# Top-k of 1024 scores in eight rows of 128, with the candidates gathered into one row, in a latent-attention kernel

## The diff under test

The scores are made as eight rows of 128, by eight accumulating products with a weight block that has one non-zero column. The four rounds of eight maxima run on the eight rows at once (`top`), and the 8 x 32 candidates are copied by a DMA into one row of 256 (`cand`). Four rounds there find the 32 largest of all (`pick`); where a candidate is not among them, `need` turns it into a value that no score has. A second DMA puts the candidates back into eight rows (`back`), and four replacements mark the kept ones in the scores (`kept`). The marks are transposed (`keep`), and their running count is made by a product with a triangle and seven with ones, summed in PSUM (`rank`). The one-hot tile is written by one comparison in place of eight. The order of the ramp and of the slot, the heads at which the selected branch's steps stand (SELECTED), and the late places are new.

```diff
@@ -84,7 +84,9 @@
         cs2=sb("cs2", [ROPE, 2, KEEP]), iota=sb("iota", [P, KEEP]), one1=sb("one1", [P, 1]), ysum=sb("ysum", [P, 2]),
         gl=sb("gl", [P, 3]), ge=sb("ge", [P, 3]), gx=sb("gx", [P, 3]), gate=sb("gate", [P, 3]),
         gm=sb("gm", [P, 1]), gs=sb("gs", [P, 1]), gr=sb("gr", [P, 1]), scale=sb("scale", [P, 1]),
-        top=sb("top", [P, 4, 8]), rkn=sb("rkn", [P, KT]), hot=sb("hot", [P, KT, KEEP]), selT=sb("selT", [P, KEEP]))
+        wimp=sb("wimp", [P, 2 * KT - 1]), score=sb("score", [KT, P]), best=sb("best", [KT, KEEP]),
+        top=sb("top", [1, 4, 8]), needles=sb("needles", [KT, KEEP]), kept=sb("kept", [KT, P]), keptT=sb("keptT", [P, KT]),
+        tri=sb("tri", [P, P]), rkn=sb("rkn", [P, KT]), hot=sb("hot", [P, KT, KEEP]), selT=sb("selT", [P, KEEP]))
 
 
 def prepare(nc, ins, K, late, ps, S):
@@ -247,6 +249,10 @@
             for name in ("wkh", "wkl"):
                 pool.memset(K[name][:, H * QK:].bitcast(F32), 0.0).then_inc(S("wk_end"), 1)
             pool.memset(late["one1"][:], 1.0).then_inc(S("one1"), 1)
+            pool.memset(late["tri"][:], 1.0).then_inc(S("tri"), 1)
+            pool.wait_ge(S("tri"), 1)
+            pool.affine_select(out=late["tri"][:], in_=late["tri"][:], pattern=[[1, P]], compare_op=ALU.is_ge, fill=0.0, base=0,
+                               channel_multiplier=-1).then_inc(S("tri"), 1)
 
             pool.wait_ge(S("wkh"), 1)
             pool.tensor_tensor(K["wkl"][:, 0:H * QK], wk[:], K["wkh"][:, 0:H * QK].bitcast(F32), ALU.subtract).then_inc(S("wkl"), 1)
@@ -254,8 +260,14 @@
                 keys = slice(BANK * c, BANK * (c + 1))
                 pool.wait_ge(S("yTh"), c + 1)
                 pool.tensor_tensor(K["yTl"][:, keys], yT[:, keys], K["yTh"][:, keys].bitcast(F32), ALU.subtract).then_inc(S("yTl"), 1)
+            pool.memset(late["wimp"][:], 0.0).then_inc(S("importance_cleared"), 1)
+            pool.wait_ge(S("importance_cleared"), 1)
+            pool.wait_ge(S("small_loaded"), SMALL)
+            pool.tensor_copy(late["wimp"][:, KT - 1:KT], wlat[:, QL + LAT:QL + LAT + 1]).then_inc(S("importance_placed"), 1)
             pool.wait_ge(S("rrms"), 1)
             pool.tensor_tensor(K["cN"][:], z[:, :, 0:KVL], rrms[:, 0:KT].unsqueeze(2).to_broadcast([P, KT, KVL]), ALU.mult).then_inc(S("cN"), 1)
+            pool.wait_ge(S("weights_loaded"), WEIGHTS)
+            pool.tensor_scalar(late["iota"][:], late["iota"][:], 1.0, None, ALU.add).then_inc(S("counted"), 1)
 
         @block.scalar
         def _(act):
@@ -382,7 +394,7 @@
 NQX = 8
 AHEAD = 3
 KEYS_AHEAD = 2
-SELECTED = [5, 7, 10, 15]
+SELECTED = [3, 7, 9, 15]
 AFTER = 6
 
 
@@ -390,26 +402,27 @@
 
 
 SLOT = [
-    (-1, "S 7", 2), (-1, "b2m", 1), (-1, "W 2"), (0, "S 0", 0), (0, "S 1", 2), (1, "mx 0 0", 0), (1, "kh"), (2, "q", 1), (-3, "wp"), (-1, "b2t", 0),
-    (2, "qr"), (0, "S 2", 2), (1, "kl"), (-2, "b2p"), (1, "mx 0 2", 0), (-1, "fin"), (-1, "W 3"), (2, "qh"), (-1, "den", 1), (0, "S 3", 2),
-    (1, "mx 0 1", 0), (0, "S 4", 1), (1, "mx 1 2", 2), (2, "ql"), (0, "W 0"), (1, "mx 1 0", 0), (1, "mx 1 1", 2), (2, "k", 1), (0, "b2s", 0),
-    (1, "mt", 0), (0, "S 5", 2), (0, "W 1"), (0, "S 6", 0), (2, "kr"),
+    (-1, "S 6", 0), (-1, "S 7", 2), (1, "kl"), (-1, "b2m", 1), (-1, "W 2"), (0, "S 0", 0), (0, "S 1", 2), (1, "kh"), (1, "mx 0 0", 0), (2, "q", 1),
+    (-3, "wp"), (-1, "b2t", 0), (2, "qr"), (0, "S 2", 2), (1, "mx 0 2", 0), (2, "qh"), (-1, "W 3"), (-1, "den", 1), (0, "S 3", 2), (-1, "fin"),
+    (1, "mx 0 1", 0), (0, "S 4", 1), (1, "mx 1 2", 2), (0, "W 0"), (1, "mx 1 0", 0), (1, "mx 1 1", 2), (2, "k", 1), (2, "ql"), (0, "b2s", 0),
+    (-2, "b2p"), (1, "mt", 0), (0, "S 5", 2), (0, "W 1"), (2, "kr"),
 ]
 
 
 
 
 RAMP = [
-    ("ynT 0", 2), ("qr 0",), ("q 0", 0), ("ql 0",), ("imp 0", 2), ("top 0 0",), ("wvo 0", 0), ("k 0", 0), ("top 0 1",), ("top 0 2",), ("top 0 3",),
-    ("kept 0 0",), ("mx 0 0 0", 2), ("kept 0 1",), ("kr 0",), ("rank 0", 1), ("qh 0",), ("mx 0 0 1", 2), ("mx 0 0 2", 0), ("sel 0", 1), ("kh 0",),
-    ("mx 0 1 1", 2), ("selv 0", 0), ("mx 0 1 0", 2), ("mx 0 1 2", 0), ("q 1", 2), ("mt 0", 0), ("kl 0",), ("qh 1",), ("qr 1",), ("k 1", 0),
-    ("ql 1",), ("selk 0", 1), ("kr 1",), ("mx 1 0 0", 2), ("kh 1",), ("kl 1",), ("S 0 0", 1), ("S 0 1", 0), ("mx 1 0 2", 2), ("S 0 2", 1),
-    ("mx 1 1 2", 0), ("qr 2",), ("S 0 3", 2), ("q 2", 1), ("S 0 4", 0), ("mx 1 1 0", 2), ("mx 1 0 1", 0), ("S 0 5", 1), ("qh 2",), ("mx 1 1 1", 2),
-    ("k 2", 0), ("W 0 0",), ("ql 2",), ("mt 1", 1), ("S 0 6", 1), ("kh 2",), ("S 0 7", 2), ("W 0 1",), ("W 0 2",), ("kl 2",), ("kr 2",),
+    ("qr 0",), ("q 0", 1), ("ynT 0", 2), ("imp 0", 1), ("top 0 0",), ("top 0 1",), ("top 0 2",), ("ql 0",), ("wvo 0", 0), ("k 0", 0), ("top 0 3",),
+    ("cand 0",), ("pick 0 0",), ("pick 0 1",), ("pick 0 2",), ("pick 0 3",), ("need 0",), ("qh 0",), ("back 0",), ("kept 0 0",), ("kept 0 1",),
+    ("kept 0 2",), ("kept 0 3",), ("mx 0 0 0", 1), ("keep 0", 2), ("kr 0",), ("kh 0",), ("rank 0", 1), ("mx 0 0 1", 2), ("mx 0 0 2", 0),
+    ("sel 0", 1), ("mx 0 1 1", 2), ("selv 0", 0), ("mx 0 1 0", 1), ("mx 0 1 2", 0), ("q 1", 2), ("mt 0", 0), ("qh 1",), ("k 1", 0), ("selk 0", 1),
+    ("kl 0",), ("qr 1",), ("kh 1",), ("ql 1",), ("kr 1",), ("mx 1 0 0", 2), ("S 0 0", 1), ("kl 1",), ("S 0 1", 0), ("mx 1 0 2", 2), ("S 0 2", 1),
+    ("mx 1 1 2", 0), ("S 0 3", 2), ("qr 2",), ("q 2", 1), ("S 0 4", 0), ("mx 1 1 0", 2), ("mx 1 0 1", 0), ("ql 2",), ("qh 2",), ("W 0 0",),
+    ("S 0 5", 1), ("mx 1 1 1", 2), ("k 2", 0), ("kr 2",), ("S 0 6", 2), ("mt 1", 1), ("kh 2",), ("S 0 7", 1), ("kl 2",), ("W 0 1",), ("W 0 2",),
 ]
 
 LATE = [
-    (2, 25, "wps 0"), (1, 28, "gate 0", 0), (2, 25, "selw 0", 1), (1, 2, "selr 0"),
+    (3, 1, "wps 0"), (1, 27, "gate 0", 0), (2, 24, "selw 0", 1), (1, 1, "selr 0"),
 ]
 
 
@@ -467,8 +480,8 @@
         q1x = sb("q1x", [QK, NQ])
         qt = sb("qt", [ROPE, NQ])
         kx = sb("kx", [QK + 2, T])
-        ka = sb("ka", [P, T])
-        kt = sb("kt", [P, T])
+        ka = sb("ka", [ROPE, H * KEEP])
+        kt = sb("kt", [ROPE, T])
 
         qH = K["qH"]
         qL = [[sb(f"qL{a}{b}", [QK, NQ], F32R) for b in range(AHEAD)] for a in range(2)]
@@ -489,15 +502,17 @@
         sel_sum = sb("sel_sum", [P, QT * 4])
         sel_rec = sb("sel_rec", [P, QT * 4])
         sel_p = sel_w = sel_d
+        work, cand = (sel_d[0:KT, 0, :], sel_d[0:KT, 1, :]), sel_s[0:1, 0:KT * KEEP]
         sel_wT = sel_s
         LO, HI, BOTH = slice(0, HALF), slice(HALF, ROPE), slice(0, ROPE)
         cosT, sinT = K["cs"][BOTH, 0, :], K["cs"][BOTH, 1, :]
         ident, wq, wp, K2 = K["ident"], K["wq"], K["wp"], K["K2"]
 
-        ROW = slice(ROPE, ROPE + 1)
-        score, work, kept = ka[ROW, :], (kt[ROW, :], K["cs"][ROW, 0, :]), K["cs"][ROW, 1, :]
-        rank = work[0]
-        gate, one1, top, hot, selT = (late[n] for n in ("gate", "one1", "top", "hot", "selT"))
+        gate, one1, hot, selT = (late[n] for n in ("gate", "one1", "hot", "selT"))
+        score, best, top = (late[n] for n in ("score", "best", "top"))
+        needles, kept, keptT = (late[n] for n in ("needles", "kept", "keptT"))
+        left = [sb(f"left{n}", [1, KT * KEEP]) for n in range(2)]
+        needle = left[0]
         block = ctx.enter_context(nc.Block())
         full = [S(f"pair{k}_filled") for k in range(RING)]
         free = [S(f"pair{k}_read") for k in range(RING)]
@@ -525,8 +540,16 @@
             sp.dma_start(kx[QK:, :], ins["key_rows"]).then_inc(S("key_rows"), 16)
             before.clear(sp)
             each = -(-len(later) // (H - AFTER))
-            for u in range(H):
-
+            for step in STEPS:
+                op, u = step[0], step[1]
+                if op == "cand":
+                    sp.wait_ge(S("best_found"), 4)
+                    sp.dma_start(cand.rearrange("a (p n) -> a p n", p=KT), best[:]).then_inc(S("candidates"), 16)
+                elif op == "back":
+                    sp.wait_ge(S("needle"), 2)
+                    sp.dma_start(needles[:], needle[:].rearrange("a (p n) -> a p n", p=KT)).then_inc(S("needles"), 16)
+                if op != "mt":
+                    continue
                 wait_read(sp, "mt", u)
                 for a in range(2):
                     sp.dma_start(qH[a][u % AHEAD][QK:QK + 1, :].bitcast(F32).rearrange("a (j p) -> a j p", p=P),
@@ -623,8 +646,9 @@
                     mm.then_inc(full[k], 1)
                 elif op == "imp":
                     wait_read(pe, "ynT", 0)
-                    for c in range(2):
-                        mm = pe.matmul(A[ROW, c, :], late["wlat"][:, QL + LAT:QL + LAT + 1], late["ynT"][:, BANK * c:BANK * (c + 1)], start=True, stop=True)
+                    for i in range(KT):
+                        mm = pe.matmul(A[0:KT, 0, 0:P], late["wimp"][:, KT - 1 - i:2 * KT - 1 - i], late["ynT"][:, P * i:P * (i + 1)], start=(i == 0),
+                                       stop=(i == KT - 1))
                     mm.then_inc(full[k], 1)
                 elif op == "gate":
```

(71 more changed lines are left out.)

## The program it belongs to

```python
scores = (x @ w_imp)[..., 0]
_, idx = jax.lax.top_k(scores, KEEP)          # KEEP = 32
idx = jnp.sort(idx, axis=1)
sel = jnp.take_along_axis(x, idx[:, :, None], axis=1)
ks = (sel @ w_selk).reshape(B, KEEP, N_HEAD, NOPE + ROPE_D).transpose(0, 2, 1, 3)
vs = (sel @ w_selv).reshape(B, KEEP, N_HEAD, V_HEAD).transpose(0, 2, 1, 3)
ks = jnp.concatenate([ks[..., :NOPE], _rope(ks[..., NOPE:], cos, sin)], axis=-1)
...
a1 = _attn(q, k1, v1, causal=True)
a2 = _attn(q, ks, vs, causal=False)
a3 = _attn(q, kw, vw, causal=True)
out = g[:, 0] * a1 + g[:, 1] * a2 + g[:, 2] * a3
return out.transpose(0, 2, 1, 3).reshape(B, T, N_HEAD * V_HEAD) @ w_proj
```

## Baseline

| | |
|---|---|
| time, median of 3 runs | 509.43 us (507.89 to 511.32) |
| the profiled execution: its time | 509.85 us |
| its span on the slowest core | 506.9 us (cores 500.9 to 506.9) |
| mean granted TensorE clock of the cores | 0.932 to 0.949 |
| busy share: PE, DVE, ACT, POOL | 86%, 74%, 55%, 59% |
| PE busy in 60 to 70 us | 6.27 of 10 us, granted clock 0.50 |
| DVE busy in 60 to 70 us | 9.80 of 10 us |

### One profiled run, no edit

How to read it: one execution, slowest core, us unless ns; L and a number is a source line. 1 busy time by engine, 2 the same in 40 slices (tenths; PEclk the granted TensorE clock), 3 DMA queues, 4 the chain that set the end, 5 groups by cost and what they waited for, 6 DMA issues and landing times. The chain is left out here.

```text
span 506.9 us, 8130 instructions; the slowest of 8 cores (500.9 to 506.9 us)
## 1 busy us (share of the span) xinstructions
PE 433.9 (86%) x2709; PEld 314.6 (62%) x2709; DVE 375.3 (74%) x701; ACT 279.8 (55%) x580; POOL 297.7 (59%) x265
## 2 busy tenths in 40 slices
PE   1775288999999999999999999999988658897796
PEld 1533276866676775776777767777765324674486
DVE  6587977697878678778778688777522399959974
ACT  2555102465655655755746646746534347887964
POOL 1320211687888887887798788888878482004110
PEclk9997555799999999999999999999999887999998
DMA  7930000000000000134000000000000120000100
GB/s 161 240 88 2 1 0 0 1 1 1 2 0 2 1 2 1 22 91 132 7 6 1 5 5 4 6 6 1 5 7 1 52 52 1 2 1 21 32 1 16
DMA packets 14219, 12.44 MB, mean 25 GB/s; under 512 B 4726, under 2 KB 11904, under 8 KB 14116
## 3 DMA queue, kind: packets, MB, share of 16 engines
q1 hardware_dynamic: 12980, 11.35, 9.4%
q10 hardware_dynamic: 1200, 0.59, 0.5%
HBM read 10.38 MB, written 0.20 MB: 21 GB/s over the span
## 5 line engine op out<-in xcount | busy, mean ns | idle before, releaser
L807 POOL TENSOR_TENSOR psum<-psum,pr 128x712 f32<-128x712 f32 (+1 forms) x96 | 142.9, 1489 | 24.1 <-ACT pr L736 17.3
L841 DVE TENSOR_REDUCE mneg<-ps 128x1 f32<-128x768 f32 (+2 forms) x96 | 103.0, 1086 | 37.9 <-PE ps L570 37.6
L736 ACT ACTIVATE pr<-ps 128x712 f32<-128x712 f32 (+2 forms) x128 | 89.0, 695 | 65.8 <-PE ps L588 63.5
L586 PE MATMUL ps<-qL,kH 96*128 96x356 f32 (+1 forms) x128 | 48.5, 379 | 1.5 <-DVE kx L825 0.6
L788 POOL TENSOR_TENSOR kLw<-kx,kHw 96x1024 fp32r<-96x1024 f32 x16 | 38.7, 2418 | 16.9 <-ACT kHw L722 16.9
L604 PE MATMUL ps<-pr,V 128*32 128x356 f32 (+2 forms) x256 | 48.1, 440 | 0.0
L604 PE MATMUL ps<-pr,cN 128*32 128x356 f32 (+2 forms) x256 | 48.1, 440 | 0.0
L586 PEld LDWEIGHTS ps<-qL,kH 96*128 96x128 f32 x128 | 24.4, 191 | 30.2 <-issue 25.5
L588 PE MATMUL ps<-qH,kHw 98*128 98x356 f32 (+1 forms) x128 | 40.9, 319 | 0.0
L704 ACT ACTIVATE kx<-ps 32x1024 f32<-32x1024 f32 x16 | 16.3, 1017 | 44.4 <-PE ps L559 44.3
L588 PE MATMUL ps<-qH,kH 98*128 98x356 f32 (+1 forms) x128 | 40.6, 318 | 0.0
(11 more groups left out here) (269 smaller groups left out, 1147.7 us busy)
## 6 DMA issues: line engine op xcount, KB each, us to landing
wqkv<-in_w_qkv SPq DMA_DIRECT2D x1, 1536.0 KB
f_vO<-f_vN SPq DMA_DIRECT2D x10, 128.0 KB, 2.3
wk<-in_w_wink SPq DMA_DIRECT2D x1, 768.0 KB, 9.6
wselk<-in_w_selk SPq DMA_DIRECT2D x1, 768.0 KB, 6.5
w<-in_w SPq DMA_DIRECT2D x1, 682.0 KB
wq<-in_w_q SPq DMA_DIRECT2D x1, 576.0 KB, 11.2
x<-in_x SPq DMA_DIRECT2D x2, 256.0 KB, 5.8
x<-in_x ACTq DMA_DIRECT2D x2, 256.0 KB, 8.6
```

Source lines behind the costliest of these rows:

```text
L586: pe.matmul(o, kH[a][kb][0:QK, keys], qL[a][b][:, lo:], start=True, stop=False)
L736: act.activation(pr[(KT * u + i) % NPR][:, :, lo:], pair(k)[:, :, lo:NQ], ACT.Exp).then_inc(free[k], 1)
L807: pool.tensor_tensor(psum[u % 2][:, :, lo:], psum[u % 2][:, :, lo:], tile[:, :, lo:], ALU.add).then_inc(S("summed"), 1)
L841: dve.tensor_reduce(mneg[:, QT * a + j:QT * a + j + 1], pair(k)[:, :, 0:w], AX.XY, ALU.max, negate=True).then_inc(free[k], 1)
```

## On the chip

Run time went down by 0.89%.

The changed kernel takes 505.24 us (median of 16 runs, the kernel before 509.65 beside it). The ratio of the undisturbed runs is 0.9911, with a 95% interval of 0.9887 to 0.9935: 0.9% faster, about 4.5 us. Runs in which one die was held at a lower clock are left out of every ratio here.

A forecast was written before the change was run, and what follows sets the result against it. The prediction took VectorE's top-k chain to hold up the ramp, about 40 to 94 us, with TensorE at clock 0.5. It summed 4.3 + 2.2 - 1.5 = 5.0 us gained, giving 504.5 us, range 499.5 to 510.

The forecast's parts named there:

- its three outcomes: Whole kernel's time: faster by over 1% with chance 0.45, within 1% 0.42, slower by over 1% 0.13.
- The chain: VectorE in the ramp, from the score copy through the search: 19.1 us before, 14.8 us after, 4.3 us less.
- the seven passes over 128 elements: VectorE's search on the eight short rows in the ramp: about 0.35 us a pass, 2.5 us in all.
- the picks: Eight passes on VectorE over the gathered row of 256 in the ramp: 0.5 us each, 4.0 us in all.
- the thresholds: Small dependent steps on VectorE within the ramp's top-k: 1.0 us.
- the two hops: Two on-chip DMA copies within the ramp's top-k: 2.3 us each, the landing time of another on-chip copy, 4.6 us.
- the five passes that mark the kept scores: VectorE passes in the ramp's top-k over 128 elements per row: 1.8 us in all.
- the transpose and the copy behind it: A step of the ramp's top-k, counted in its 14.8 us: 0.6 us.
- The wide comparison: After the search in the ramp: one comparison replaces eight taking 3.4 us and removes TensorE's 2.2 us wait.
- The scores: TensorE in the ramp: sixteen short passes at 0.22 us each, 3.5 us, some 1.5 us more on the path.
- The loop: Steady state, 130 to 355 us: TensorE busy 220.3 of 225 us, at most 4.7 us to win, none counted.
- The slow side that was named: Each hop takes 4 us, new slot order costs TensorE 0.3 us a head over 16 heads: about 513 us.

## Afterwards

### Why the forecast of a gain of about 5 us came true, and where its sum was off

**What was forecast.** The top-k chain on VectorE holds up the ramp of the attention stage; in narrower rows it gets 4.3 us shorter, one wide comparison takes a 2.2 us wait from TensorE, the longer product for the scores costs 1.5 us, the loop over the heads is full and gives nothing: 5.0 us gained, 504.5 us, range 499.5 to 510. Measured were 505.24 us, 4.5 us gained by the ratio 0.9911. The direction and the size are right. The terms are not all right: the ramp gained 7.4 us, 2.4 more than forecast (most of it one term that was priced at 1.5 us and cost 0.1), and some 1.5 us were lost behind it, which was not forecast. These two misses pull against each other, so it is in part luck that the sum came out within 0.7 us of the measured time. Of its three outcomes the forecast gave most, 0.45, to over 1% faster; the 0.9% that came is within 1%, which had 0.42.

**The main cause.** The gain is the new top-k in the ramp: VectorE's chain of passes from the score copy to the rank matmuls is 4.9 us shorter, and one wide comparison takes another 2.5 us off the way from the rank matmuls to the gather. The new top-k in the old order of work took 504.3 us where the kernel before took 509.3 beside it, the whole gain. The new order with the old top-k took 512.8 us, slower. And what was added to this path came back in the time: 3.2 us more in the two DMA hops made the kernel 3.0 us slower, the eight narrow comparisons put back 2.4 us (3.1 and 3.0 by the ratios, to about 1.5 us each). The two parts don't share the net gain by their lengths: with the eight comparisons back, the kernel with the chain 4.9 us shorter was only 0.3% (some 1.5 us) faster than the kernel before, since what is lost behind the ramp comes off as well. No run has the shorter chain alone in the old order.

**The chain, right and a little under.** Forecast were 4.3 us less from the score copy to the rank matmuls; it was 4.9 on the median core (19.12 to 14.21 us). The terms: the seven passes over 128 elements 2.4 us (forecast 2.5), the picks 3.8 (4.0), the thresholds 0.85 (1.0), the two hops 1.98 and 1.88 (2.3 each), the five passes that mark the kept scores 1.9 (1.8). One term was too small: the transpose and the copy behind it took 1.1 us (0.6). The hops were taken from a copy of 128 KB that lands after 2.3 us; these of 1 KB take 0.3 to 0.4 less. The page "DMA: Bandwidth & Descriptors" of the Trainium skill ("Anatomy of one DMA") gives about 2.0 us of fixed cost for a DMA issued on the software path, most of it the confirmed landing in the target memory. These hops go over a hardware queue, and the traces agree with the size: 1.9 to 2.0 us for 1 KB, and a second copy behind a landed one 1.6 us.

**The wide comparison, right.** 2.2 us of wait on TensorE were forecast to go; from the first rank matmul to the gather it took 2.5 us less, and with the eight comparisons back the wait of 2.20 us was back and the time 2.4 us higher.

**The scores, the step that was wrong.** Sixteen short passes were priced at 0.22 us each, the rate of the rank matmuls at a granted clock of 0.50, and so at 1.5 us more on the path. Where the scores are made the clock is 1.00 on most cores, and there sixteen passes of 128 columns take 1.91 us where four of 512 took 1.88. A price read at half clock was put on a stretch at full clock. At half clock they cost no more either: on two cores of the kernel after, with a mean clock of 0.54 and 0.56 over the passes, the sixteen take 3.5 and 3.3 us, and with the old top-k in the new order four of 512 took 3.55 at 0.52. The term is +0.1 us on the median core. The score matmuls before on the slowest core, and after on core 0, one of the two at the lower clock:

```profile
40.85 1.88 PE L627 MATMUL ps<-ynT,wlat 128*1 128x512 f32 x4 [0.80 <-ACT ynT L746]
```

```profile
39.85 3.46 PE L650 MATMUL ps<-ynT,wimp 128*8 128x128 f32 x16 [1.45 <-ACT ynT L775]
```

What did shift the scores is the order, which puts the query product and its copies first, and gives the score matmuls the PSUM pair that the query product has filled. TensorE's wait ahead of them is 1.45 to 1.6 us in place of 0.2 to 0.8: on the cores at full clock until VectorE's last read of the query product (L856), on the others until ScalarE's copy of the transposed tokens. On the cores whose clock is 1.00 from the start of the stage (two before, four after) the first score matmul starts 3.99 us behind it in place of 3.20; on the others it was 3.6 to 4.8 us and is 4.9 to 5.5.

**The loop, right, but what lies around it gave back.** From the mT of head 2 to that of head 15 the change moves 0.2 us, as forecast, and the new slot alone gives 0.9992 (0.9971 to 1.0013). From head 0 to head 2 the kernel after takes 0.8 us more, and in the last layers 0.95 more. The first goes with the new order: with the new top-k in the old order that stretch takes 42.5 us, where the kernel before takes 43.15 and the kernel after 43.95. The last layers' program is unchanged, and the difference there goes for the most part with TensorE's granted clock. Busy time of the last 20 us of the kernel before on core 0 and of the kernel after on core 7 (stretch, length, PE, PEld, DVE, ACT, POOL, clock, DMA):

```profile
484.50:504.50 20.00, 15.40 (x125) 14.24 (x125) 11.12 (x41) 9.38 (x29) 2.69 (x6) 1.00 0.04 11
```

```profile
481.50:501.50 20.00, 16.00 (x121) 15.20 (x120) 10.30 (x40) 8.49 (x25) 2.68 (x6) 0.91 0.04 11
```

A clock of 0.91 over 20 us is 3.6 us at half clock (20 x 0.09 x 2). Before, three cores of eight have it; after, five, and in the kernel with the new top-k in the old order seven. From the last matmul of the last head's projection to the end these fifteen cores take 110.1 to 110.9 us, and the other nine, at 0.98 or more, 108.5 to 109.6. The clock of these 20 us is not all of it: with the old top-k and only the new slot, a core at 1.00 took 111.7 us there. Why more cores are at the lower clock isn't shown. The page "TensorE: Matmul & The Clock Gate" of the Trainium skill ("What's actually happening") says that what watches TensorE's activity runs free and doesn't start with the kernel, so that the moment of a change of clock shifts from run to run; the profiles agree in that the same program has cores at 0.50 and cores at 1.00 in the same stretch of the ramp, and they don't settle the last layers.

**The clock in the ramp was not a gain of its own.** Between 10 and 60 us behind the stage start the median core spent 47.7 us at half clock before and 40.3 after. On the two slowest cores the fixed stretch from 46 to 96 us shows it, before and then after:

```profile
46.00:96.00 50.00, 34.55 (x130) 29.07 (x131) 39.59 (x48) 12.72 (x22) 10.27 (x7) 0.52 0.00 1
```

```profile
46.00:96.00 50.00, 40.49 (x164) 33.87 (x165) 33.93 (x59) 18.12 (x30) 14.68 (x10) 0.59 0.00 1
```

Full clock comes 2.8 to 6.9 us behind the first S matmul of head 0 on the cores before, and 3.0 to 6.8 after: it follows the work and comes earlier as the work does. On the slowest core TensorE still runs all of its ramp work behind the ranks, from 57.8 to 88 us, at 1.2 GHz.

**The slow side that was named** was that each hop takes 4 us and the new slot 0.3 us a head. The hops took 1.9 to 2.0, and the new slot in the old ramp cost nothing (508.9 us against 509.2). The cost of the order came with the ramp's: with the old top-k, the ramp order alone made the kernel 1.4% slower (515.9 us against 509.2), and ramp and slot together 0.8% (512.8 against 509.3).

### What to carry to other kernels

The search on one partition cost by the length of its row (1.22 us a pass over 1024 elements, 0.28 over 128). The same search on eight rows of an eighth, with two small DMA hops of about 2 us each to bring the candidates together and back, paid here, where eight such search passes, a scan of 2.96 us and three passes more stood in a row and TensorE waited for the last of them. Before pricing a step by a row of the same kind, look at the granted clock of both stretches: 0.22 us a pass at 0.50 was 0.12 at 1.00. Where an order of work is changed together with the work, run each alone: here the order alone was a loss that the sum did not show.

### What the runs showed of the hardware

- MAX8 and MATCH_REPLACE8 take 0.28 and 0.27 us over 128 elements a partition, 0.42 and 0.40 over 256, 1.22 and 1.20 over 1024. The 128 are on eight partitions at once and the others on one, and the three lie on one line of about 1.05 ns an element, so the eight rows cost nothing beside one. Loading the eight values takes 0.08 us. The scan over 1024 elements took 2.96 us, 2.4 times an ordinary pass over them.
- Eight comparisons of 128x32 took 3.43 us and one of 128x256 with both operands broadcast 0.43.
- A 1 KB copy within SBUF kept its waiting engine idle for 1.88 to 1.98 us, and a second one issued when the first had landed for 1.6 us more.
- Cores that run the same program stand at different granted clocks in the same stretch: the sixteen score passes took 1.91 us on six cores and 3.3 and 3.5 us on two. With the query product ahead of the transposes the score matmuls took 3.2 to 3.6 us, at a mean clock of 0.50 to 0.59, on 15 of 40 profiled cores; with the transposes first none of 24 took over 2.4 us.
- Sixteen passes of 128 columns took TensorE as long as four of 512: 1.91 us against 1.88 at clock 1.00.
